# Causal mask of the local-attention layers: from a mask product on TensorE to one VectorE pass per head

### Which function is being tuned?

```python
B, S, D = 16, 128, 256                 # x is [16, 128, 256]
# residual block "L1_ffn": two layers over x seen as [2, 2048, 256], heads of 64, 8 heads, windows of 128
def local_attention(q, k, v):          # per window of 128 queries: the window before and its own
    ...
    sim = jnp.einsum('bhwid,bhwjd->bhwij', bq, bk)
    mask = (i < j) | (i > j + WINDOW) | (j == -1)
    sim = jnp.where(mask, -jnp.finfo(sim.dtype).max, sim)
    attn = jax.nn.softmax(sim, axis=-1)
    out = jnp.einsum('bhwij,bhwjd->bhwid', attn, bv)
def _layer(x, wqkv, qs, ksc, wo, lg, lb, w1, b1, w2, b2):
    h = shift_token(x)
    q, k, v = split(h @ wqkv)
    q = l2norm(q) * qs;  k = l2norm(k) * ksc
    q, k = rotary_xpos(q, k)
    x = x + local_attention(q, k, v) @ wo
    h = layer_norm(shift_token(x)) * lg + lb
    a, g = jnp.split(h @ w1 + b1, 2, axis=-1)
    return x + (a * jax.nn.gelu(g)) @ w2 + b2
for l in range(2):
    x = _layer(x, ...)
# around it: x + tanh(g) * block(layernorm(x)) for eight blocks, attention and feed-forward in turn
```

### What does the change do?

TensorE no longer writes the mask; each head's product starts its own PSUM region. For each head VectorE runs one `tensor_tensor_reduce`: it adds the f32 mask (in SBUF) to the 128 x 128 scores, multiplies by -1, writes the result to a new SBUF tile `masked`, and reduces it by minimum into `mx`, which is then the negated row maximum, as before. So 8 instructions per item with a written result stand where two `tensor_reduce` over 128 x 512 stood. ScalarE reads `masked` with scale -1 instead of PSUM. In ScalarE's list, the exponentials of the second group move behind both `squares`, and `outputs` moves behind the first `squares`.

```diff
--- before.py
+++ after.py
@@ -1528,6 +1528,8 @@
         qT, kT = ph.sb("qT", [P, 4, P]), ph.sb("kT", [P, 4, P])
         v = ph.sb("v", [P, 3, INNER])
         pr = ph.sb("pr", [P, 2, 2, 512])
+        masked = ph.sb("masked", [P, 2, 4, P])
+        causal = c.consts[:, C_CAUSAL:C_CAUSAL + P]
         mx, sm, rs = (ph.sb(n, [P, 2, LH]) for n in ("mx", "sm", "rs"))
         pT, oT = ph.sb("pT", [P, 2, 512]), ph.sb("oT", [P, 4, P])
         st, mvf = ph.sb("st", [P, 2, 12]), ph.sb("mvf", [P, 2, 2])
@@ -1633,14 +1635,11 @@
                 pe.wait_ge(s_qT, s.n + 1)
                 pe.wait_ge(s_kT, s.n + 1)
                 after(pe, s_exp, 2 * s.n)
-                for r in range(2):
-                    nc.tensor.matmul(psS[:, r], c.ident16[:, :], c.causal[:, :, :].rearrange("p a k -> p (a k)"),
-                                     start=True, stop=False, skip_group_check=True)
                 for k in range(4):
                     for r in range(2):
                         half = slice(64 * r, 64 * r + 64)
                         mm = nc.tensor.matmul(psS[:, r, k * P:(k + 1) * P], qT[half, k], kT[half, k],
-                                              start=False, stop=True, skip_group_check=True)
+                                              start=True, stop=True, skip_group_check=True)
                         if k == 3:
                             mm.then_inc(s_S, 1)
 
@@ -1770,8 +1769,8 @@
                 after(act, s_pt, 2 * s.n - 2)
                 for k in range(4):
                     h = 4 * r + k
-                    ins = nc.scalar.activation(pr[:, s.p, r, k * P:(k + 1) * P], psS[:, r, k * P:(k + 1) * P], ACT.Exp,
-                                               bias=mx[:, s.p, h:h + 1])
+                    ins = nc.scalar.activation(pr[:, s.p, r, k * P:(k + 1) * P], masked[:, r, k], ACT.Exp,
+                                               bias=mx[:, s.p, h:h + 1], scale=-1.0)
                 ins.then_inc(s_exp, 1)
 
             def turned_weights(s):
@@ -1827,7 +1826,7 @@
                     act.wait_ge(s_qkT, 2 * s.n + w + 1)
                     after(act, s_S, 2 * s.n)
                     nc.scalar.activation(to[:, :].rearrange("p k t -> p (k t)"), psP[:, w], ACT.Copy).then_inc(done, 1)
-            rounds([(turned_weights, -2), (at(exps, 0), -1), (outputs, -2), (at(squares, 0), 0), (at(exps, 1), -1), (at(squares, 1), 0), (values_in, 0), (affine, -3),
+            rounds([(turned_weights, -2), (at(exps, 0), -1), (at(squares, 0), 0), (outputs, -2), (at(squares, 1), 0), (at(exps, 1), -1), (values_in, 0), (affine, -3),
                     (rows, 1), (gelu_table, -3), (at(gates, 0), -3), (at(gates, 1), -3), (at(gates, 2), -3), (turned, 0)])
 
         @block.vector
@@ -1866,8 +1865,11 @@
             def tops(s, r):
                 dve.wait_ge(s_S, 2 * s.n + r + 1)
                 after(dve, s_exp, 2 * s.n - 2)
-                nc.vector.tensor_reduce(mx[:, s.p, 4 * r:4 * r + 4], psS[:, r].rearrange("p (h k) -> p h k", h=4), AXX, ALU.max,
-                                        negate=True).then_inc(s_mx, 1)
+                for k in range(4):
+                    h = 4 * r + k
+                    ins = nc.vector.tensor_tensor_reduce(masked[:, r, k], psS[:, r, k * P:(k + 1) * P], causal, -1.0, 3e38,
+                                                         ALU.add, ALU.min, mx[:, s.p, h:h + 1])
+                ins.then_inc(s_mx, 1)
 
             def turned_weights(s):
                 dve.wait_ge(s_pt, 2 * s.n + 2)
```

### Where does the old version spend its time?

How to read it: one execution, slowest core, us unless ns; L and a number is a source line. 1 busy time by engine, 2 the same in 40 slices (tenths; PEclk the granted TensorE clock), 3 DMA queues, 4 the chain that set the end, 5 groups by cost and what they waited for, 6 DMA issues and landing times. The chain is left out here.

```text
span 1753.7 us, 38864 instructions
## 1 busy us (share of the span) xinstructions
PE 1646.8 (94%) x12068; PEld 1302.1 (74%) x12068; DVE 1182.4 (67%) x3494; ACT 963.4 (55%) x2713; POOL 930.5 (53%) x1247
## 2 busy tenths in 40 slices
PE   7999679989989999999999999899988999999998
PEld 4777458867746777777777777768876798977886
DVE  4787646636756777777777777557875376647875
ACT  4677425546625656665666566447772143426775
POOL 2356565557645555555555555233765244457762
PEclk9999879999999999999999999999997999999999
DMA  4333156657220000000000000013333345542200
GB/s 158 94 104 117 62 191 198 183 177 237 60 107 4 4 6 4 4 4 5 5 4 5 6 4 4 6 53 108 134 137 124 102 138 152 148 149 76 76 26 25
DMA packets 79672, 140.31 MB, mean 80 GB/s; under 512 B 11728, under 2 KB 61104, under 8 KB 77296
## 3 DMA queue, kind: packets, MB, share of 16 engines
q1 hardware_dynamic: 65744, 98.22, 18.5%
q0 software_dynamic: 13728, 39.60, 6.2%
HBM read 84.88 MB, written 50.82 MB: 77 GB/s over the span
## 5 line engine op out<-in xcount | busy, mean ns | idle before, releaser
L1730 PE MATMUL L1f_psQ<-L1f_xT,arena 128*128 128x128 f32 x1408 | 173.8, 276 | 0.9 <-ACT L1f_xT L1804 0.9
L1730 PEld LDWEIGHTS L1f_psQ<-L1f_xT,arena 128*128 128x128 f32 x1408 | 170.9, 193 | 4.5 <-ACT L1f_xT L1804 1.1
L1604 POOL TENSOR_TENSOR L1f_pr<-L1f_pr,L1f_rs 128x512 f32<-128x512 f32 x64 | 66.6, 1040 | 173.1 <-DVE L1f_rs L1906 118.2
L2131 POOL DMA_INDIRECT outs_L2f<-L2f_tiles_ys,L2f_tiles_spot x79 | 76.4, 968 | 112.3 <-DVE L2f_tiles_spot L2415 95.8
L1822 ACT ACTIVATE L1f_sg<-L1f_psQ,vec1f 128x128 f32<-128x128 f32 x192 | 63.4, 364 | 132.1 <-PE L1f_psQ L1730 129.5
L1658 PE MATMUL L1f_psQ<-arena,L1f_hT 128*128 128x512 f32 x256 | 118.4, 605 | 0.6 <-ACT L1f_hT L1811 0.6
L1614 POOL TENSOR_TENSOR L1f_rot<-L1f_qn,L1f_sinT 128x256 f32<-128x256 f32 x128 | 117.8, 951 | 0.0
L1597 POOL TENSOR_TENSOR L1f_rn<-L1f_ss,L1f_root_c 128x8 f32<-128x8 f32 x64 | 105.3, 1648 | 16.8 <-DVE L1f_ss L1896 14.1
L2131 POOL DMA_INDIRECT outs_L0f<-L0f_tiles_ys,L0f_tiles_spot x79 | 75.7, 959 | 58.4 <-ACT L0f_tiles_ys L2290 51.6
L1773 ACT ACTIVATE L1f_pr<-L1f_psS,L1f_mx 128x128 f32<-128x128 f32 x256 | 72.9, 372 | 41.2 <-DVE L1f_mx L1869 41.2
L1945 DVE SCALAR_TENSOR_TENSOR L1f_hid<-L1f_psQ,vec1f,L1f_sg 128x128 f32<-128x128 f32 x192 | 60.7, 343 | 51.0 <-ACT L1f_sg L1822 50.9
(11 more groups left out here) (531 smaller groups left out, 4664.3 us busy)
## 6 DMA issues: line engine op xcount, KB each, us to landing
L0f_tiles_xs<-rows_L0f SPq DMA_DIRECT2D x79, 144.0 KB
L2f_tiles_xs<-rows_L2f SPq DMA_DIRECT2D x79, 144.0 KB
arena<-in_w_L2f SPq DMA_DIRECT2D x8, 1120.0 KB
arena<-in_w_L1f SPq DMA_DIRECT2D x8, 1088.0 KB, 7.2
L1x_got<-outs_L0f SPq DMA_DIRECT2D x16, 512.0 KB, 4.1
L3x_got<-outs_L2f SPq DMA_DIRECT2D x16, 512.0 KB, 3.4
arena<-in_w_L0f SPq DMA_DIRECT2D x8, 768.0 KB, 4.8
rows_L0f<-zero SPq DMA_DIRECT2D x31, 144.0 KB
```

The costliest lines, as they stand in the source:

```text
L1604: nc.gpsimd.tensor_tensor(a, a, rs[:, s.p, 4 * r:4 * r + 4].unsqueeze(2).broadcast_to([P, 4, P]), ALU.mult).then_inc(s_scaled, 1)
L1730: mm = nc.tensor.matmul(out, w, xT[:, k], start=(k == 0), stop=(k == KC - 1), skip_group_check=True)
L2131: nc.gpsimd.indirect_dma_start(r.outs, bass.IndirectOffsetOnAxis(spot[:, t % YR:t % YR + 1], 0), ys[:, t % YR], None).then_inc(r.s_out[t % ...
```

### How long did it take before?

| | before |
|---|---|
| median of 3 runs | 1754.69 us (1753.88 to 1755.22) |
| profiled execution, own time | 1755.64 us |
| its span in the trace | 1753.7 us |
| mean granted TensorE clock | 0.981 |
| TensorE matmul busy over the span | 1646.8 us (94%) |
| VectorE busy | 1182.4 us (67%) |
| ScalarE busy | 963.4 us (55%) |
| GpSimd busy | 930.5 us (53%) |
| local layers, from 620 to 740 us: TensorE busy | 120.00 of 120.00 us, granted clock 1.00 |
| the same stretch: VectorE, ScalarE, GpSimd busy | 88.03, 73.62, 66.61 us |

### What was predicted before the run?

TensorE was taken to bound the local layers; removing 0.59 us per item, less VectorE's excess beyond 1.4 us of absorbing waits, was put at 0.17 us x 32 = 5.5 us gained, giving 1749 us, range 1737 to 1768.

### Did it help?

About level: a run takes 0.24% more time than it did.

| | before | after |
|---|---|---|
| median | 1755.82 us (1752.44 to 1762.40, 37 runs) | 1760.47 us (1756.33 to 1767.68, 37 runs) |
| ratio, 95% interval | | 1.0024 [1.0017, 1.0031], about 4.2 us slower |
| profiled execution, own time, its span | 1755.64, 1753.7 us | 1760.06, 1758.2 us |

The first line of the page after, busy time of each engine: TensorE has 6 us less work, VectorE 18 us more.

What follows compares the result with a forecast made beforehand.

Steps and rivals of the forecast that it cites:

- the mask products: On TensorE in the local layers: two products take 0.59 us per item, so removal gives at most 18.9 us.
- a gain of 0.17 us in every round: Local layers, per item: the net gain with 0.38 us per head as likeliest, times 32 items 5.5 us.
- TensorE's wait for the gated products: Ahead of the down projection: VectorE's excess beyond the absorbed 1.4 us becomes TensorE waits, with hardly any slack there.
- three waits: Behind the maxima: 0.61 and 0.84 us, and 0.69 us of GpSimd, together absorb some 1.4 us on VectorE.
- the pass per head: On VectorE: 0.34 to 0.42 us per head with accumulator read, 1.4 to 2.0 us more per item than before.
- The new order on ScalarE: ScalarE's list, second exponentials behind the squares: protects the roots and should cost nothing.

### Why was the prediction wrong?

The prediction was a gain of 5.5 us, to 1749 us. The kernel became 4.2 us slower (ratio 1.0024 [1.0017, 1.0031], 1760.47 us). That is inside the stated range of 1737 to 1768 us, but it is a loss and not the gain that was forecast; "slower" had been given a chance of 0.36.

**The main cause.** In the last 12 rounds of the local layers the update of X and its statistics stand ahead of the maxima (the new passes) in VectorE's fixed list. There the chain from the maxima through the exponentials, sums, roots, normalised queries and gated products back to TensorE was already 19.38 us long in the kernel before, measured by leaving out the mask products alone. TensorE's own round was 19.43 us. The change made this chain 0.37 us longer, to 19.75 us, so each late round lost 0.32 us and the 12 together 4.0 us. Putting the mask products back on TensorE left 19.74 us, which shows that TensorE's own work did not set them. Moving the update of X behind the maxima, with no work taken away, brought 19.02 us and a kernel 9.3 us faster than before. In the traces these 4.0 us cancel what the earlier rounds gained, and what is left as the loss is the end of the stage, 2.6 us more (below). Against the forecast, which was a gain of 0.17 us in every round, the late rounds are 6.0 us off, the earlier ones 0.6 us the other way, and the end 2.6 us.

**What was right.** TensorE bounds most of the stage, and the new passes lengthen a chain that falls back on TensorE's wait for the gated products. That wait of 0.44 us is in the trace after, at the down projection, where the prediction looked for it, but only in the late rounds.

**Step that failed: one round stood for 32.** The prediction let three waits absorb some 1.4 us of VectorE's extra work (0.61 us ahead of the weight sums, 0.84 us of VectorE ahead of the sums of squares, 0.69 us of GpSimd ahead of the roots), read them from one round at 780 us, the first of rounds 15 to 19, and multiplied by 32. In those five rounds the gain was 0.44 us each, and not 0.17. In the 12 late rounds the slack isn't there: in the kernel before, the 0.84 us is 0.21 and the 0.69 us is absent, and the chain as a whole had 0.05 us to spare. In the early rounds these waits are as long as at 780 us, but only 0.09 us came back, because another wait takes over: TensorE's, for VectorE's copy of the turned weights, which comes behind the centring of the rows. The mask products had filled it. That is read from the timelines; the early rounds take 19.33 us also where only the mask products are left out, so it is no effect of the passes.

**Term mis-sized: the mask products.** They were put at their busy time, 0.59 us per item and 18.9 us in all. Where nothing else stands in the way, a round without them is 0.44 us shorter (19.43 against 18.99), which is 14 us for 32. The prediction's own sum needs this smaller value: 0.38 us per head is 3.04 us, 1.68 more than before, 0.28 behind the 1.4 absorbed; 0.59 less 0.28 is 0.31 and not the 0.17 that was multiplied by 32.

**Term mis-sized: the pass per head.** It was put at 0.34 to 0.42 us, a pass of some 0.3 us and an accumulator read of 60 to 130 ns one behind the other. It takes 0.21 us: a pass lasts 285 ns and its read 83 ns, but the next pass starts before either has ended. Eight take 1.7 us against 1.27 us for two whole reductions. VectorE's busy time grew by 0.6 us per item (18.0 us over 32), about a third of the 1.4 to 2.0 us forecast. With this term right and the rest as it stood, the 1.4 us of waits would have absorbed all of it and the forecast would have been a gain of 14 us or more, so it isn't why the sign was wrong.

**Term left out: the exponentials.** Four of them take 1.28 us from SBUF and 1.14 us from PSUM. Reading them from PSUM again, which leaves the mask out of the weights, brought the late rounds from 19.75 to 19.61 us, so this is 0.14 us of the 0.37. The rest is, by the timelines, the first group's maxima, ready after 0.95 us instead of 0.71.

**Term left out: the end of the stage.** It takes 2.6 us more. When the pipeline drains, TensorE has nothing but the item at hand, and its wait for the attention output grew from 1.75 to 2.48 us. Each half of the change lengthens it: it was 2.11 us with the mask products left out alone and 2.14 us with the passes alone. Behind that wait the granted clock fell to 0.51 for three microseconds, the lower of its two levels (1.2 of 2.4 GHz), and did not in the kernel before. The later start of the output projection is 0.8 us of the 2.6 and the slower stretch behind it 1.65. With ten products whose result nobody reads put into the wait the clock stayed at 1.00 and the end was 3.1 us shorter, about half of it a later fall that the kernel before has too and whose own waits were not filled. With them the whole kernel took 0.9999 [0.9988, 1.0010] of the time before, against 1.0024 [1.0017, 1.0031], so a busy wait is worth time in the median of the runs too; how often the clock falls, one trace can't say. The Trainium skill, "TensorE: Matmul & The Clock Gate", section "What's actually happening", says that the clock follows how busy the engine has been of late; the traces agree in that each fall stands behind idle time of TensorE, but the same wait is followed by a fall in one execution and not in another.

**The new order on ScalarE** was said to protect the roots. Taking it back changed no round: 19.33, 18.99 and 19.75 us either way, and a timed ratio of 1.0032 against 1.0024 with overlapping intervals.

**The sum.** Filling of the pipeline and rounds 1 to 19: -4.0 us. Rounds 20 to 31: +4.0. End: +2.6. Together 2.6 us in the traces, a little under the timed interval of 3.0 to 5.4 us. The missing microsecond or so is open; each trace is one execution.

### What carries over to other kernels?

In a software pipeline, cut the stage by the distance between equal instructions of neighbouring rounds, look at one round of each kind, and read the slack of a chain from the tightest; work taken from the engine that sets the pace gives back only the distance to the next chain, here 0.05, 0.09 or 0.44 us out of 0.44. Before adding work to a latency chain, look at what stands ahead of it in the same engine's list: a piece that nobody waits for, like the update of X here, belongs in the wait behind the chain's first link. The end, in which the pipeline drains, has its own waits and its own clock, and is costed by itself.

### What did the runs show of the hardware?

- A `tensor_tensor_reduce` over 128 x 128 f32 (PSUM and SBUF in, SBUF out, one value per row) runs every 0.21 us in a row of eight, though one lasts 285 ns and its accumulator read 83 ns: neighbours overlap. On ScalarE the accumulator read is 193 ns.
- ScalarE's exponential over 128 x 128 takes 390 ns from SBUF and 369 ns from PSUM, and in a row of four 0.30 against 0.26 us per instruction. The Trainium skill, "VectorE: DVE Perf Modes", section "The TRN2 errata", gives 224 fixed cycles for a ScalarE source in SBUF and 172 for PSUM, at 1.2 GHz; by that an estimate of 43 ns per instruction, which agrees with the 40 ns in a row of four; the durations of single instructions differ by 21 ns.
- At the end of the stage the granted clock fell behind waits of TensorE of 2.48, 2.48 and 2.36 us (the changed kernel, the one with ScalarE's old order, the one with exponentials from PSUM) and stayed at 1.00 behind 1.75, 1.51, 2.11 and 2.14 us (the kernel before, the update of X moved, the mask products left out, both masks). The length of the wait alone doesn't decide it: in the third round it fell behind 2.08 and 2.05 us (the mask products left out, the update of X moved) and stayed at 1.00 behind 2.06, 2.07, 2.07 and 2.08 us in four other kernels. Behind the waits of 1.35 and 0.90 us ahead of the last item's feed-forward products it fell in seven of the eight executions, and not in the one with the ten added products further ahead. What decides it is open.
